# Two post-norm layers on one core: the eight-expert layer run densely, or only for the chosen two experts of each row

**Profiler page.** The page is one execution under the profiler, slowest core; times in us unless marked ns, Lnnn a source line. Parts: engine busy times, 40 slices in busy tenths (PEclk is TensorE's granted clock), DMA queues, the critical chain, the costliest instruction groups (busy, mean ns, idle before and its releaser), DMA issues.

```text
span 1185.6 us, 17091 instructions
## 1 busy us (share of the span) xinstructions
PE 1077.4 (91%) x6336; PEld 625.3 (53%) x6336; DVE 823.9 (69%) x1789; ACT 715.7 (60%) x1130; POOL 441.8 (37%) x388
## 2 busy tenths in 40 slices
PE   4197789999999999999999999999999998898996
PEld 2054445555565546555565556655565545554553
DVE  3664667677867777777868777687867767667633
ACT  4563584567746693777647684568756782466321
POOL 0332324242543355351543445234543444114322
PEclk9597799899999999999999999999999999898999
DMA  6430000000010001000010001000010000000000
GB/s 237 159 107 18 1 1 1 19 1 2 1 36 19 1 2 36 19 1 1 1 36 19 1 1 36 19 1 1 1 37 1 1 19 18 1 1 1 1 18 19
DMA packets 14626, 26.40 MB, mean 22 GB/s; under 512 B 592, under 2 KB 12880, under 8 KB 14544
## 3 DMA queue, kind: packets, MB, share of 16 engines
q1 hardware_dynamic: 14544, 25.32, 6.5%
HBM read 21.12 MB, written 4.19 MB: 21 GB/s over the span
## 4 chain that ended last, share of the span: by engine, by line
PE 72%; ACT 14%; DVE 7%; issue 3%; POOL 2%; DMA 1%; SPq 0%; POOLq 0%; DVEq 0%; ACTq 0%
PE bank L435 23%; PE bank L437 21%; PE bank L436 21%; PE bank L453 2%; PE bank L549 2%; ACT dt L818 1%; ACT dt L822 1%; DVE X L1100 1%; ACT dt L827 1%; PE bank L634 1%; ACT L755 1%; ACT hTh L762 1%; ACT L827 1%; ACT L832 1%; ACT pj L832 1%
## 5 line engine op out<-in xcount | busy, mean ns | idle before, releaser
L1199 POOL TENSOR_TENSOR hTl<-sg,hTh 128x512 f16<-128x512 f32 (+1 forms) x176 | 216.6, 1231 | 460.2 <-ACT hTh L762 459.7
L435 PE MATMUL bank<-xTh,Wh 128*128 128x512 f16 (+3 forms) x592 | 228.8, 386 | 25.7 <-DVE xTl L1018 12.2
L437 PE MATMUL bank<-xTh,Wl 128*128 128x512 f16 (+3 forms) x592 | 228.0, 385 | 0.0
L436 PE MATMUL bank<-xTl,Wh 128*128 128x512 f16 (+3 forms) x592 | 228.0, 385 | 0.0
L755 ACT ACTIVATE sg<-bank 128x512 f32<-128x512 f32 (+1 forms) x176 | 104.0, 595 | 192.3 <-PE bank L437 171.9
L959 DVE SCALAR_TENSOR_TENSOR sg<-bank,sg 128x512 f32<-128x512 f32 (+1 forms) x176 | 119.8, 686 | 135.0 <-PE bank L437 105.3
L435 PE MATMUL bank<-Wh,hTh 128*128 128x256 f16 (+1 forms) x704 | 192.5, 273 | 4.9 <-POOL hTl L1199 4.9
L436 PE MATMUL bank<-Wl,hTh 128*128 128x256 f16 (+1 forms) x704 | 191.6, 272 | 0.0
L437 PE MATMUL bank<-Wh,hTl 128*128 128x256 f16 (+1 forms) x704 | 191.5, 272 | 0.0
L762 ACT ACTIVATE hTh<-sg 128x512 f16<-128x512 f32 (+1 forms) x176 | 109.5, 623 | 21.7 <-DVE sg L959 17.5
L435 PE MATMUL bank<-yTh,Wh 128*128 128x512 f16 x256 | 98.1, 383 | 21.2 <-POOL yTl L1191 20.1
(11 more groups left out here) (169 smaller groups left out, 2046.8 us busy)
## 6 DMA issues: line engine op xcount, KB each, us to landing
pj<-in_wpack_dram SPq DMA_DIRECT2D x11, 1018.0 KB, 4.8
xa<-in_x_dram SPq DMA_DIRECT2D x8, 512.0 KB, 4.1
tok<-in_x_dram SPq DMA_DIRECT2D x8, 512.0 KB, 4.1
out_dram<-tok SPq DMA_DIRECT2D x8, 512.0 KB, 2.9
X<-in_const_dram SPq DMA_DIRECT2D x1, 959.0 KB, 4.6
sm<-in_small_dram SPq DMA_DIRECT2D x1, 279.0 KB, 4.9
```

Of the source, the lines that this page charges most:

```text
L435: pe.matmul(dst, lhs[0], rhs[0], start=first, stop=False, skip_group_check=True)
L436: pe.matmul(dst, lhs[0], rhs[1], start=False, stop=False, skip_group_check=True)
L437: return pe.matmul(dst, lhs[1], rhs[0], start=False, stop=last, skip_group_check=True)
L1199: pool.tensor_tensor(hTl[0:m, n % HR, :], sg[0:m, n % SR, :], hTh[0:m, n % HR, :], ALU.subtract).then_inc(h_lo, 1)
```

**Timings so far.**

- time, median of 2 (range): 1186.41 us (1186.04 to 1186.79)
- the profiled execution: its time, its span: 1187.36 us, 1185.6 us
- TensorE matmul (PE) busy, matmuls: 1077.4 us (91%), 6336
- VectorE (DVE) busy: 823.9 us (69%)
- ScalarE (ACT) busy: 715.7 us (60%)
- GpSimd (POOL) busy: 441.8 us (37%)
- chain that ended last, by engine: PE 72%, ACT 14%, DVE 7%, issue 3%, POOL 2%, DMA 1%
- DMA: 26.40 MB, mean 22 GB/s; 237 GB/s in the first of 40 slices
- mean granted clock of TensorE: 0.96 of full speed

**Task.**

```python
# x: 4096 rows of 256; E, K, F = 8, 2, 176; FS = 352
scores = softmax(x @ gate_weight.T)               # 8 experts
topk_w, topk_idx = top_k(scores, 2); topk_w /= sum(topk_w) + 1e-20
cw = zeros(T, 8).at[rows, topk_idx].add(topk_w)   # two nonzero shares in each row
g = silu(einsum('th,efh->tef', x, w_gate)) * einsum('th,efh->tef', x, w_up)
y = einsum('te,teh->th', cw, einsum('tef,ehf->teh', g, w_down))
y = y + (silu(x @ sw_gate.T) * (x @ sw_up.T)) @ sw_down.T      # the shared expert
# before it: normalised qkv, exp and cumulative sums, a gated product (1024 wide), a layer of low-rank
# adapters, and a scan over 512 channels with a gate (512 wide)
```

**Patch.** The shared expert stays as it was (its three tiles). The 11 dense expert tiles of a unit, the spreading matmul and the product with `cw` are gone. The router gets matmuls of its own (8 columns), the two chosen experts of a row are known on VectorE, and the units are taken in five rounds: (0,1), (2,3), (4,5), (6), (7). In a round, two matmuls and a run of small VectorE operations count the rows of each expert and give each (row, expert) pair a place, where each expert begins at a multiple of 128. GpSimd scatters the rows to those places in DRAM by indirect DMA. Tiles of 128 sorted rows are then run in pairs by a new chain M: the rows are loaded and transposed, gate and up are one product of 352 columns, Silu and product follow, the hidden rows are transposed, go down, and are stored to DRAM. The weights of a tile's expert come from DRAM by an index that SyncE reads from SBUF; they are split into high and low parts once, at the start, and written to DRAM. A chain E gathers each row's two results by indirect DMA, adds them with their shares on VectorE, and does the last norm and the store. The number of tiles is fixed at the worst case: 23 for a round of two units, 15 for a round of one, 99 in all, in 52 pairs. The order strings and the bank string are new. A line of "..." marks what is left out (the order strings, the rest of the small operations, and renamed indices).

```diff
-HR = 4
+HR = 3
 SR = 2
+NW = 3
+ND = 3
+NG = 4
+ROUNDS = [(0, 1), (2, 3), (4, 5), (6,), (7,)]
+MAXT = 24
+FH = F1 // 2
...
+XP = ([(W_AT["eg"][0] + k * (HID + E1) + EG_S, EX, ("gu", k, 0)) for k in range(KD)]
+      + [(W_AT["eu"][0] + k * HID + EU_S, EX, ("gu", k, 1)) for k in range(KD)]
+      + [(W_AT["ed"][0] + (SH + a) * D, n * D, ("down", a, n)) for a, n in ((0, 6), (6, RT - 6))])
...
+FFNS = ([(0, u) for u in range(4)] + [(1, 0), (1, 1), (0, 4), (0, 5), (1, 2), (1, 3), (0, 6), (0, 7)]
+        + [(1, u) for u in range(4, U)])
...
+def tiles_in(r):
+    return len(ROUNDS[r]) * TT * 2 + E1 - 1
+def pairs_in(r):
+    return -(-tiles_in(r) // 2)
...
+            def chain_x():
+                for j, (_, n, what) in enumerate(XP):
+                    sp.wait_ge(expert_lo, j + 1)
+                    if what[0] == "gu":
+                        for h in range(2):
+                            src = staged[j % 2][:, h * EX:(h + 1) * EX].rearrange("p (e f) -> p e f", f=F1)
+                            dst = gu_dram[:, :, h, what[1], what[2], :].rearrange("e p f -> p e f")
+                            sp.dma_start(dst, src).then_inc(expert_out[j % 2], 16)
...
+            def chain_m():
+                for r in range(len(ROUNDS)):
+                    sp.wait_ge(scattered, rows_sent(r))
+                    for p in range(pairs_in(r)):
+                        q = m_pair[r, p]
+                        if q >= 2:
+                            sp.wait_ge(xsT_lo, q - 1)
+                        src = sorted_x[r % 2][2 * p * P:(2 * p + 2) * P, :].rearrange("(a p) d -> p a d", p=P)
+                        sp.dma_start(xs[q % 2][:], src).then_inc(xs_in[q % 2], 16)
+                        yield
...
+                for (r, p, a), g in m_tile.items():
+                    if p == 0 and a == 0:
+                        sp.wait_ge(expert_ok, r + 1)
+                    e = sp.value_load(expert[r % 2][0:1, 2 * p + a:2 * p + a + 1], min_val=0, max_val=E1 - 1)
+                    if g >= NW:
+                        sp.wait_ge(hs_ok, g - NW + 1)
+                    src = gu_dram[bass.ds(e, 1)].rearrange("o p h k g f -> (o p) (h k g f)")
+                    sp.dma_start(guw[g % NW][:].rearrange("p h k f -> p (h k f)"), src).then_inc(gu_in[g % NW], 16)
+                    yield
...
+                    if g >= ND:
+                        sp.wait_ge(ys_ok, m_pair_of(g - ND) + 1)
+                    src = down_dram[bass.ds(e, 1)].rearrange("o q a h d -> (o q) (a h d)")
+                    sp.dma_start(downw[g % ND][0:FH].rearrange("p a h d -> p (a h d)"), src).then_inc(down_in[g % ND], 16)
+                    yield
...
+            def chain_y():
+                for r in range(len(ROUNDS)):
+                    for p in range(pairs_in(r)):
+                        sp.wait_ge(ys_ok, m_pair[r, p] + 1)
+                        if r >= 2 and p == 0:
+                            sp.wait_ge(yg_used, (ROUNDS[r - 2][-1] + 1) * 2 * TT)
+                        n = len(sides(r, p))
+                        dst = sorted_y[r % 2][2 * p * P:(2 * p + n) * P, :].rearrange("(a p) d -> p a d", p=P)
+                        sp.dma_start(dst, ys[:, 0:n, :]).then_inc(y_out, 16)
+                        yield
...
-                        if which and i >= SH:
-                            dst = claim(("H", which, u, i, "cw"))
-                            if i == SH:
-                                pe.wait_ge(partsT_ok[s].sem, partsT_ok[s].at(c, 2))
-                            pe.matmul(dst[:], selcols("sel_cw", i - SH, P), partsT[s][:], start=True,
-                                      stop=True).then_inc(hidden_in, 1)
-                            yield
...
+            def chain_m():
+                for r in range(len(ROUNDS)):
+                    n = len(ROUNDS[r]) * TT * G
+                    dst = claim(("M", r, "rank"))
+                    for u in ROUNDS[r]:
+                        pe.wait_ge(chosen_ok[u % B].sem, chosen_ok[u % B].at(u // B, 1))
+                    src = chosenb[:].rearrange("p t g -> p (t g)")[:, 0:n]
+                    pe.matmul(dst[:, 0:n], square("tri"), src, start=True, stop=True)
+                    pe.matmul(dst[:, 64:64 + n], square("all"), src, start=True, stop=True).then_inc(m_full, 1)
+                    yield
+                    def turned(p):
+                        q = m_pair[r, p]
+                        dst = claim(("M", r, "xt", p))
+                        pe.wait_ge(xs_in[q % 2], 16 * (q // 2 + 1))
+                        for a in sides(r, p):
+                            for k in range(KD):
+                                at = (2 * a + k) * P
+                                mm = pe.transpose(dst[:, at:at + P], xs[q % 2][:, a, k * P:(k + 1) * P], ident[:])
+                        mm.then_inc(m_full, 1)
+                    turned(0)
+                    yield
+                    for p in range(pairs_in(r)):
+                        for a in sides(r, p):
+                            g = m_tile[r, p, a]
+                            dst = claim(("M", r, "gu", p, a))
+                            if a == 0:
+                                pe.wait_ge(xsT_lo, m_pair[r, p] + 1)
+                            pe.wait_ge(gu_in[g % NW], 16 * (g // NW + 1))
+                            for k in range(KD):
+                                mm = mm3(dst[:, 0:2 * F1], (xsTh[:, a, k, :], xsTl[:, a, k, :]),
+                                         (guw[g % NW][:, 0, k, :], guw[g % NW][:, 1, k, :]), k == 0, k == KD - 1)
+                            mm.then_inc(m_full, 1)
+                            yield
+                        if p + 1 < pairs_in(r):
+                            turned(p + 1)
+                            yield
+                        dst = claim(("M", r, "ht", p))
+                        for a in sides(r, p):
+                            pe.wait_ge(hs_ok, m_tile[r, p, a] + 1)
+                            for b in range(2):
+                                at = (2 * a + b) * P
+                                mm = pe.transpose(dst[0:FH, at:at + P], hs[:, a, b * FH:(b + 1) * FH], ident[:])
+                        mm.then_inc(m_full, 1)
+                        yield
+                        dst = claim(("M", r, "dn", p))
+                        pe.wait_ge(hsT_lo, m_pair[r, p] + 1)
+                        for a in sides(r, p):
+                            g = m_tile[r, p, a]
+                            pe.wait_ge(down_in[g % ND], 16 * (g // ND + 1))
+                            for b in range(2):
+                                w = downw[g % ND]
+                                mm = mm3(dst[:, halves(a)], (hsTh[0:FH, a, b, :], hsTl[0:FH, a, b, :]),
+                                         (w[0:FH, b, 0, :], w[0:FH, b, 1, :]), a == 0 and b == 0, b == 1)
+                        mm.then_inc(m_full, 1)
                         yield
...
+                            pe.wait_ge(xT_lo[s].sem, xT_lo[s].at(c, 6))
+                            for t in range(TT):
+                                cut = slice(t * P, (t + 1) * P)
+                                for k in range(KD):
+                                    mm = mm3(dst[:, t * G:(t + 1) * G], (xTh[s][:, k, cut], xTl[s][:, k, cut]),
+                                             wcols("eg", k, EG_S, M0, E1), t == 0 and k == 0, k == KD - 1)
                         mm.then_inc(full[s].sem, 1)
...
+                    def high(p):
+                        n = len(sides(r, p))
+                        act.wait_ge(m_full, m_at[r, "xt", p])
+                        src = m_bank(r, "xt", p)[:, 0:n * KD * P].rearrange("p (a k n) -> p a k n", k=KD, n=P)
+                        act.activation(xsTh[:, 0:n], src, ACT.Copy).then_inc(xsT_hi, 1)
+                    high(0)
+                    yield
+                    for p in range(pairs_in(r)):
+                        n = len(sides(r, p))
+                        for a in sides(r, p):
+                            act.wait_ge(m_full, m_at[r, "gu", p, a])
+                            act.activation(hs[:, a, :], m_bank(r, "gu", p, a)[:, 0:F1], ACT.Silu,
+                                           scale=IWS).then_inc(hs_silu, 1)
+                            yield
+                        if p + 1 < pairs_in(r):
+                            high(p + 1)
+                            yield
+                        act.wait_ge(m_full, m_at[r, "ht", p])
+                        src = m_bank(r, "ht", p)[0:FH, 0:2 * n * P].rearrange("p (a b n) -> p a b n", b=2, n=P)
+                        act.activation(hsTh[0:FH, 0:n], src, ACT.Copy).then_inc(hsT_hi, 1)
+                        yield
+                        act.wait_ge(m_full, m_at[r, "dn", p])
+                        if m_pair[r, p]:
+                            act.wait_ge(y_out, 16 * m_pair[r, p])
+                        src = m_bank(r, "dn", p)[:, 0:n * D].rearrange("p (a d) -> p a d", d=D)
```

(174 more changed lines are left out.)

583 lines of the change are left out of this document (402 added, 181 removed).

**Forecast.** The prediction took TensorE to bound the kernel: 1186 us less a net 140 us gives 1046 us, plus 24 for the last pairs, 25 for ranking and transfers and 10 for middle waits: 1105 us, 8 in 10 between 1035 and 1215.

**Outcome.** Change in run time: +2.2%.

The changed kernel takes 1212.92 us (median of 2 runs, 1209.88 to 1215.96) against 1186.41 us: ratio 1.0223, 95% interval [1.0112, 1.0334]. It is slower by about 26 us, where 1105 us and a gain of 81 us were forecast. The interval shows that it is slower; it does not show that it is slower by more than 2%.

The account below looks back on a forecast made before the run.

Parts of the forecast that it names:

- TensorE's work: On TensorE over the whole kernel: dense tiles remove 380 us, new work comes in, net loss 140 us.
- the last round: At the end: eight pairs in series, 57 us, 33 already counted; ranking, scatter, load, gather and last store add 25 us.
- VectorE stays level: On VectorE: the tiles' subtractions and products, mixing and ranking give back the 120 us freed by the dense tiles.
- The added work: On TensorE: 99 sorted tiles at 2.23 us take 221 us, 192 router matmuls at 97 ns another 19 us.
- 1046 us, if its idle time stayed as it is: Whole kernel: the time after a net TensorE loss of 140 us, with TensorE's idle time unchanged.
- 10 us added for waits in the middle: Middle of the kernel: added TensorE waits cost only 10 us, as added idle time lies mainly at the end.
- The named way to the slower side: SyncE's one queue: 52 pairs each wait 4.8 us for late weight loads, 250 us back, about 1290 us; slower by over 2%: 0.17.

**Why the prediction was wrong.**

**The main cause.** TensorE's work was not what set the pace. The change took 138 us off TensorE's busy time (1077.4 to 939.7 us), but its idle time rose by 160 us (108 to 268 us): by 92 us between 240 and 960 us, where it now waits for short steps of other engines, and by 49 us from 1080 us on, where the last round, the 15 sorted tiles of the last 512 rows, has nothing left to run beside it. Two runs price the two parts. With 32 of the 88 dense expert tiles taken from the kernel before, 138 us of TensorE work, and nothing added, it took 1140.65 us instead of 1187.3: 47 us, a third. The changed kernel without its last round took 1141.6 us; with the last round 1212.9 us: 71 us. Less 47 and plus 71 is 24 of the 26 us by which it is slower. That sum joins runs of two different kernels, and that it comes out so close is partly luck: the two shortened kernels take the same time, although TensorE is busy for 896.9 us in the changed one and for 970.1 us in the other. So the 84 tiles of the earlier rounds come out dearer than their work; this is measured, not explained step by step.

**Right in size, partly by luck: TensorE's work.** The forecast was that TensorE loses 140 us and that VectorE stays level. Busy time fell from 1077.4 to 939.7 us, and VectorE's went from 823.9 to 822.9 us. In TensorE's number two errors cancel. The added work was priced too high: a float32 transpose and a router matmul were taken at the length of a weight load, 152 and 97 ns, but in dense stretches at the higher clock they start 109 and 25 ns apart. From such distances a sorted tile is about 1.98 us of TensorE and not 2.23, and all that was added about 201 us and not 240, an estimate. Against that, TensorE was busy at the lower clock for 119 us instead of 44, which made its work about 37 us longer.

**Wrong, and the step that failed: "1046 us, if its idle time stayed as it is", with 10 us added for waits in the middle.** A busy share of 91%, hardly a gap in the middle and a chain of waits that is 72% TensorE were read as a bound by TensorE. They show only that TensorE nearly always had something to do; the chain gives to TensorE whatever it was doing when its order came to the next light step (the light steps are the short, dependent instructions of adapters, scan, norms and router). Under the expert tiles lay a second limit: the kernel before takes 1059.6 us without any expert tile, where 806 us would be left if TensorE set the pace, and the changed kernel without sort and tiles takes 1027.8 us. In these two TensorE idles for 287 and 268 us behind short steps of other engines, in the first for instance 57 us behind norms on VectorE and 33 us behind a Silu. Dense tiles wait for little and fill such gaps. The sum took them away and let the idle time grow by 59 us, 49 at the end and 10 in the middle; it grew by 160. At the end it was the 49 us; between 240 and 960 us it was 92 us, and some 19 us came in the other stretches.

**Nearly right: the last round.** The forecast gave it 57 us for eight pairs in series and 25 us for ranking, scatter, load, gather and store, 82 us in all, of which 33 were counted with the tiles. Measured: 61 us for the pairs, and 20 us before them and 22 us behind them in which TensorE does nothing. So the 25 us were too few: they priced transfers, and the ranking takes 6 us on VectorE and the eight indirect DMAs of the scatter 10 us in a row on GpSimd. Leaving the round out saves 71 us and not 103, as part of it hides the end of the round before. So the error of 108 us (1105 to 1213) does not come from here: without the last round the sum stood at 1023 us and 1141.6 us was measured.

**The named way to the slower side was another one.** Late weight loads were feared, with 250 us put on the 1046 us. All matmuls on loaded weights waited 1.0 us for them. Waiting for the rows' trips through DRAM is not the cause in the middle either: with rows, stores and gather cut loose from each other, and all the work kept, the kernel took 1205.5 us, and the last unit's last input was no earlier (1083 us against 1077).

**The clock takes a part.** In the records TensorE's clock is at 2.4 or at 1.2 GHz; it stood at 1.2 GHz for 258 us of the changed kernel and for 94 us of the one before, and it fell where TensorE had just been waiting, as in the 20 us without a matmul before the last round's tiles, whose mean is 0.54 of full speed. Between 240 and 960 us the mean went from 1.00 before the change to 0.93 after it, and from 1080 us to the end from 0.97 to 0.74. With 472 idle matmuls put into 49 of the gaps the mean of the whole kernel rose from 0.893 to 0.947 and the time fell to 1197.9 us, still 0.9% slower than before [0.7%, 1.1%]. The Trainium skill, page "TensorE: Matmul & The Clock Gate", section "What's actually happening", says that the default state is throttled and that activity releases the throttle; by that rule work taken from TensorE makes what is left dearer wherever it leaves gaps, and the traces agree: the kernel before was granted 0.85 of full speed without any expert tile, against 0.96 with them.

**What stays open.** Whether the floor of about 1030 to 1060 us comes from the data's own order (scan, norm, router, one after the other) or from the fixed order of the instruction streams was not tried; no other order was run. How much of the 92 us in the middle is the engines' own share of the sort, the ranking on VectorE and the indirect DMAs on GpSimd, stays open too: no run left these out alone. Nor was it tried to put the last unit's ranking in front of the tiles of the round before it, where the trace shows 20 us between the known choice and the first ranking step.

**What to carry to other kernels.**

A busy engine is not yet the one that sets the time: before work is priced at its full duration, leave it out of the kernel, adding nothing, and see what comes back; here it was a third. Work that depends on nothing in flight costs less time than its busy time says, because it fills the waits of the rest; to replace it by less work in longer chains is to trade filler for waits. And a sort by data must wait for the last choice, so little hides its last round: here it cost 71 us for 15 of 99 tiles. It may pay to make that round small, or to keep something independent to run beside it; neither was tried here.

**What the runs showed of the hardware that was not expected.**

An indirect DMA of 128 rows of 1 KB holds GpSimd for about 1.0 us, and from one start to the next it is 1.3 us, so the eight of the last scatter take 10 us in a row in which GpSimd splits no hidden tile. The Trainium skill, page "GPSIMD Engine Reference", section "Key points", tells to use this engine for indirect DMAs as the only option. The trace fits, as all 128 of them stand on GpSimd, in one stream with its arithmetic, and take 138 us of its 462 us; no run here tried another engine. The added traffic, 133.7 MB instead of 26.4 MB at a mean of 111 GB/s, held up few matmuls: they waited for transfers for 24 us in all, of which 21 are the one wait at the start of the last round.
